# A post-norm decoder block: weight preparation regrouped, base products in own banks, new engine orders

## What was changed

- The V third of the QKV weights, the projection weights and the base weights are loaded to tiles that are idle at the start (`x1`, `x2`, `o_nat`, `on_b`), and the constants, the biases and the weights have separate semaphores.
- The Q and K thirds are turned before batch 0, the V third in a stage `early`, the projection in a stage `late` after the first products of batch 0, the router and base weights in `base_turn` inside batch 0's attention. The `wo` and LoRA weights are loaded after batch 0's context; TensorE waits for them in `b4`.
- Batch 0's QKV products alternate between PSUM banks 0, 2 and 3; the first three have no `keep_on` before them, and each of the others waits for the write of the one three before it.
- In the last batch, the base products go to banks 2 and 3; three of the four groups are issued ahead of `c2_gates`, whose `keep_on` is gone. The LoRA product is a stage of its own. The last batch's output leaves in two transfers, one for each token tile.
- The stage orders of all engines, before, in and after the loop, are new. Among them: the score and value stages `b3_s` 0 to 2 and `b3_w` 0 and 1 of a batch are now at the end of an iteration, and part of `c2` in the next one.

```diff
-        router_nat = x2[0:E, 0, :]
+        router_nat = o_fb[0:E, 0:2, :].rearrange("p a b -> p (a b)")
...
+        raw_v = [x1[:, :, :], x2[:, :, :]]
+        raw_proj = [as_rows(o_nat), as_rows(on_b)]
+        raw_base = raw_v
...
+        def ff_bank(b, t):
+            return 2 + t if isinstance(b, int) and b == NB - 1 else 1
+        def nat_bank(b, w):
+            return (0, 2, 3)[w] if isinstance(b, int) and b == 0 else 0
...
+            for n in range(2):
+                sp.dma_start(raw[n], rows(d["L0_attn_qkv_w"], 4 * n, 4)).then_inc(raw_in[n].sem, 16)
+            x_load(0)
+            for n in range(2):
+                sp.dma_start(raw_v[n], rows(d["L0_attn_qkv_w"], 8 + 2 * n, 2)).then_inc(v_in.sem, 16)
+            sp.dma_start(cf[:, :], d["const_f"]).then_inc(cf_in.sem, 16)
+            sp.dma_start(cb[:, P:], d["const_b"][:, P:CB]).then_inc(cb_in.sem, 16)
+            sp.dma_start(qkv_bias[:, :], row(d["L0_attn_qkv_b"]).to_broadcast([P, 3 * C])).then_inc(bias_in.sem, 16)
+            for n in range(2):
+                sp.dma_start(raw_proj[n], rows(d["L0_attn_proj_w"], 2 * n, 2)).then_inc(proj_in.sem, 16)
...
+            for dst, src in early_loads[:2]:
                 sp.dma_start(dst, src).then_inc(w_in.sem, 16)
+            sp.wait_ge(signed.sem, 2)
+            sp.wait_ge(summed.sem, 2)
+            sp.dma_start(wq_raw, d["L0_xattn_Wq"].rearrange("(k p) n -> p k n", p=P)).then_inc(mix_in.sem, 16)
+            for dst, src in early_loads[2:]:
+                sp.dma_start(dst, src).then_inc(w_in.sem, 16)
+            sp.wait_ge(turned.sem, 3)
+            for n, w in enumerate(("Wsk", "Wk")):
+                sp.dma_start(wk_raw[:, n * KT:(n + 1) * KT, :],
+                             d["L0_xattn_" + w].rearrange("(k p) n -> p k n", p=P)).then_inc(mix_in.sem, 16)
+            for n, w in enumerate(("Wsv", "Wv")):
+                sp.dma_start(wkv[:, 2 + n, :, :], d["L0_xattn_" + w].rearrange("(k p) n -> p k n", p=P)).then_inc(wv_in.sem, 16)
             def late(b):
-                raw_load(4)
-                sp.dma_start(router_nat[:, :], d["L0_ffn_router_w"]).then_inc(rout_in.sem, 16)
-                loads = [(wkv[:, 2 + n, :, :], d["L0_xattn_" + w].rearrange("(k p) n -> p k n", p=P))
-                         for n, w in enumerate(("Wsv", "Wv"))]
-                loads += [(lora_b[:, :], d["L0_ffn_lora_B"].rearrange("e r n -> (e r) n"))]
+                sp.wait_ge(signed.sem, 4)
+                sp.wait_ge(summed.sem, 4)
+                for n in range(2):
+                    sp.dma_start(raw_base[n], rows(d["L0_ffn_base_w"], 2 * n, 2)).then_inc(base_in.sem, 16)
+                sp.dma_start(router_nat, d["L0_ffn_router_w"]).then_inc(rout_in.sem, 16)
...
+            for n in range(2):
+                act.wait_ge(raw_in[n].sem, 16)
+                act.activation(sgn[n], raw[n], ACT.Sign).then_inc(signed.sem, 1)
+            def turned_keep(n):
                 act.wait_ge(turned.sem, n + 1)
                 act.activation(qkv_sign[:, :, n * C:(n + 1) * C].rearrange("p k (j o) -> p k j o", j=4),
                                ps[:, 2 * n:2 * n + 2, :].bitcast(BF16).rearrange("p b (k j o) -> p (b k) j o", k=2, j=4),
                                ACT.Copy).then_inc(kept.sem, 1)
+            turned_keep(0)
+            turned_keep(1)
+            act.wait_ge(v_in.sem, 32)
+            for n in range(2):
+                act.activation(sgn[0][:, 2 * n:2 * n + 2, :], raw_v[n], ACT.Sign).then_inc(signed.sem, 1)
+            def early(b):
+                turned_keep(2)
             def late(b):
+                act.wait_ge(proj_in.sem, 32)
+                for n in range(2):
+                    act.activation(sgn[1][:, 2 * n:2 * n + 2, :], raw_proj[n], ACT.Sign).then_inc(signed.sem, 1)
+            def base_keep(b):
+                if not (isinstance(b, int) and b == 0):
+                    return
                 act.wait_ge(turned.sem, 5)
...
-                    ins = norm_apply(z_c, rs_c, 0, z_c, t)
-                ins.then_inc(y_here.sem, 1)
+                    norm_apply(z_c, rs_c, 0, z_c, t).then_inc(y_here.sem, 1)
...
+            for n in range(2):
+                pe.wait_ge(signed.sem, n + 1)
+                sign_turn(n)
+            pe.wait_ge(zeroed.sem, 3)
             pe.wait_ge(kept.sem, 1)
-            for _ in range(8):
-                pe.matmul(bank(1), eyeb, bc("sel"), start=True, stop=True)
-            pe.wait_ge(kept.sem, 2)
-            pe.wait_ge(summed.sem, 4)
-            pe.matmul(bank(3)[:, 0:4], ones, abs_sums[:, :], start=True, stop=True).then_inc(total.sem, 1)
...
+            for n in range(2):
+                pe.wait_ge(signed.sem, n + 1)
+                sign_turn(n)
+            pe.wait_ge(zeroed.sem, 3)
             pe.wait_ge(kept.sem, 1)
-            for _ in range(8):
-                pe.matmul(bank(1), eyeb, bc("sel"), start=True, stop=True)
-            pe.wait_ge(kept.sem, 2)
-            pe.wait_ge(summed.sem, 4)
-            pe.matmul(bank(3)[:, 0:4], ones, abs_sums[:, :], start=True, stop=True).then_inc(total.sem, 1)
-            pe.wait_ge(kept.sem, 3)
-            pe.wait_ge(pkept.sem, 1)
-            pe.wait_ge(scaled.sem, 5)
-            pe.wait_ge(w_in.sem, W_IN)
-            pe.wait_ge(zeroed.sem, 3)
+            def early(b):
+                pe.wait_ge(signed.sem, 4)
+                sign_turn(2)
+                pe.wait_ge(cf_in.sem, 16)
+                pe.wait_ge(summed.sem, 4)
+                pe.matmul(bank(1)[:, 0:4], ones, abs_sums[:, 0:4], start=True, stop=True).then_inc(total.sem, 1)
+                pe.wait_ge(cb_in.sem, 16)
             def late(b):
+                pe.wait_ge(signed.sem, 6)
+                sign_turn(3)
+            def proj_total(b):
+                if not (isinstance(b, int) and b == 0):
+                    return
+                pe.wait_ge(kept.sem, 3)
+                pe.wait_ge(summed.sem, 6)
+                pe.matmul(bank(4)[:, 0:2], ones, abs_sums[:, 4:6], start=True, stop=True).then_inc(total.sem, 1)
+            def base_turn(b):
+                if not (isinstance(b, int) and b == 0):
+                    return
+                pe.wait_ge(pkept.sem, 1)
+                pe.wait_ge(scaled.sem, 4)
                 pe.wait_ge(rout_in.sem, 16)
                 for k in range(KT):
-                    mm = pe.transpose(bank(4)[:, k * E:(k + 1) * E], router_nat[0:E, k * P:(k + 1) * P], eye[0:E, 0:E])
+                    mm = pe.transpose(bank(5)[:, k * E:(k + 1) * E], router_nat[0:E, k * P:(k + 1) * P], eye[0:E, 0:E])
                 mm.then_inc(turned.sem, 1)
                 pe.wait_ge(kept.sem, 4)
-                pe.wait_ge(raw_in[0].sem, 48)
+                pe.wait_ge(base_in.sem, 32)
                 for k in range(KT):
                     for j in range(4):
-                        mm = pe.transpose(bank(4 + k)[:, j * P:(j + 1) * P], raw[0][:, j, k * P:(k + 1) * P], eye)
+                        mm = pe.transpose(bank(4 + k)[:, j * P:(j + 1) * P], raw_base[j // 2][:, j % 2, k * P:(k + 1) * P], eye)
                 mm.then_inc(turned.sem, 1)
                 pe.wait_ge(kept.sem, 5)
...
-                pe.wait_ge(late_in.sem, LATE_IN)
...
-                    keep_on(b, 0, 3)
-                    if n == 0:
+                    if isinstance(b, int) and b == 0:
+                        pe.wait_ge(kept.sem, min(n, 2) + 1)
+                        if n == 0:
+                            xq_here(pe, b)
+                        if n >= 3:
+                            keep_on(b, 0, 3)
+                            nat_here(pe, b, n - 2)
+                    elif n == 0:
                         xq_here(pe, b)
                     else:
                         nat_here(pe, b, n)
                     for k in range(KT):
-                        mm = pe.matmul(bank(0), xq_t[:, k, t * P:(t + 1) * P], qkv_sign[:, k, w * C:(w + 1) * C],
+                        mm = pe.matmul(bank(nat_bank(b, w)), xq_t[:, k, t * P:(t + 1) * P], qkv_sign[:, k, w * C:(w + 1) * C],
...
+                    if isinstance(b, int) and b == 0:
+                        pe.wait_ge(pkept.sem, 1)
+                        pe.wait_ge(kept.sem, 5)
...
             def b4(b, t, n):
+                if isinstance(b, int) and b == 0:
+                    pe.wait_ge(late_in.sem, LATE_IN)
...
             def c2_gates(b):
-                keep_on(b, NB - 1, 15)
                 gm_here(pe, b)
                 for t in range(T):
                     mm = pe.transpose(bank(1)[:, t * P:(t + 1) * P], gm[:, t, :], eye)
...
             def c2(b, t, half):
                 if half == 0:
-                    if t == 0:
+                    if isinstance(b, int) and b == NB - 1:
+                        x2t_here(pe, b)
+                        ob_read(pe, b)
+                    elif t == 0:
                         gmt_here(pe, b)
                     else:
                         zc_here(pe, b, 1)
```

(121 more changed lines are left out.)

259 lines of the change are left out of this document (110 added, 149 removed).

## The program it belongs to

```python
# 1: 16 heads of 32; heads attend to each other within a token; bitlinear QKV and projection
w_scale = max(mean(abs(w)), 1e-5);  w_q = sign(w)
x_scale = max(max(abs(x), axis=-1), 1e-5);  x_q = round(x / x_scale * 127)
bitlinear = x_q @ w_q.T * (x_scale * w_scale / 127) + b
# chunks of 128 tokens:
attn = softmax(einsum('blhd,blgd->blhg', q, k) * scale)
out = attn @ v + q @ kv_state;  kv_state = kv_state * decay + k.T @ v
y = bitlinear(rmsnorm(out) * norm_w, proj_w, proj_b)

# 2: 32 query heads, 8 key heads of 16; two key sources, causal window of 64, ALiBi
q = concat([ctx, x]) @ Wq
k, v = x @ Wk, x @ Wv;  ssm_k, ssm_v = ctx @ Wsk, ctx @ Wsv
wei = softmax(where(mask, q @ concat([ssm_k, k]).T / 4 + bias, -inf))
y = (wei @ concat([ssm_v, v])) @ Wo

# 3: base linear plus top 2 of 8 LoRA experts of rank 16
base = x @ base_w.T + base_b
gate = top2(softmax(x @ router_w.T + router_b)), renormalized
y = base + 2.0 * ((x @ lora_A) * gate) @ lora_B
```

## Baseline

| | |
|---|---|
| Time, median of three | 990.68 us (988.96 to 991.64) |
| The profiled execution: time, span | 988.25 us, 986.4 us |
| TensorE busy | 831.1 us, 84% of the span |
| VectorE, ScalarE, GpSimd busy | 520.7, 325.1, 85.7 us |
| Mean granted TensorE clock | 0.98 |
| DMA | 27.08 MB |
| Chain that ended last | TensorE 60%, ScalarE 15%, VectorE 14%, issue 6% |

### Profiler output for the unedited kernel

How to read it: one execution, slowest core, us unless ns; L and a number is a source line. 1 busy time by engine, 2 the same in 40 slices (tenths; PEclk the granted TensorE clock), 3 DMA queues, 4 the chain that set the end, 5 groups by cost and what they waited for, 6 DMA issues and landing times.

```text
span 986.4 us, 22679 instructions
## 1 busy us (share of the span) xinstructions
PE 831.1 (84%) x10257; PEld 522.6 (53%) x10257; DVE 520.7 (53%) x1058; ACT 325.1 (33%) x420; POOL 85.7 (9%) x103
## 2 busy tenths in 40 slices
PE   3678687888998899889998899889987988798985
PEld 2345466346644585358644674458544754374342
DVE  4345448443874567544854387445844481425222
ACT  5142221434225321543134422532154313230420
POOL 1101101100210021000300021001100010010010
PEclk9799999999999999999999999999999999899999
DMA  8910100000002000100010000200000000000000
GB/s 317 206 51 23 43 3 1 23 23 3 1 2 65 2 2 1 44 23 2 2 44 22 3 2 1 65 2 2 1 23 23 2 1 1 22 2 1 1 22 22
DMA packets 18815, 27.08 MB, mean 27 GB/s; under 512 B 5400, under 2 KB 7576, under 8 KB 18720
## 3 DMA queue, kind: packets, MB, share of 16 engines
q1 hardware_dynamic: 18432, 24.84, 8.5%
q10 hardware_dynamic: 288, 0.80, 0.2%
HBM read 21.44 MB, written 4.19 MB: 26 GB/s over the span
## 4 chain that ended last, share of the span: by engine, by line
PE 60%; ACT 15%; DVE 14%; issue 6%; SPq 2%; DMA 2%; POOL 1%; ACTq 0%; POOLq 0%; DVEq 0%
ACT p_b L700 9%; PE ps L1040 7%; PE ps L1074 6%; PE ps L963 5%; PE ps L1113 5%; DVE max_b L1352 4%; PE ps L946 4%; PE ps L1005 4%; PE ps L981 3%; PE ps L800 2%; SPq L458 2%; PE ps L1049 2%; PE ps L873 2%; PE ps L971 1%; PE ps L852 1%
## 5 line engine op out<-in xcount | busy, mean ns | idle before, releaser
L700 ACT ACTIVATE p_b<-ps 128x2048 f32<-128x2048 f32 x64 | 106.5, 1664 | 102.3 <-PE ps L1049 102.3
L1352 DVE TENSOR_REDUCE max_b<-ps 128x4 f32<-128x768 f32 (+2 forms) x160 | 106.0, 711 | 39.3 <-PE ps L1019 34.1
L1040 PE MATMUL ps<-q_b,k_b 32*128 32x512 f32 (+1 forms) x512 | 66.7, 591 | 26.1 <-ACT p_b L700 23.5
L1005 PE MATMUL ps<-k_b,q_b 32*128 32x192 f32 (+2 forms) x1024 | 56.3, 334 | 21.2 <-DVE max_b L1352 15.7
L1378 DVE STREAM_TRANSPOSE o_nat<-ps 128x512 f32<-128x512 f32 x32 | 21.0, 695 | 96.7 <-PE ps L1065 96.7
L1074 PE MATMUL ps<-wo,o_fb 128*128 128x512 f32 x128 | 62.9, 630 | 4.0 <-DVE o_fb L1394 4.0
L1065 PE MATMUL ps<-p_b,v_b 128*32 128x256 f32 (+1 forms) x1024 | 61.7, 358 | 2.7 <-ACT p_b L700 2.0
L1113 PE MATMUL ps<-base_t,x_t 128*128 128x512 f32 x128 | 62.6, 615 | 1.3 <-DVE x L1457 0.9
L1005 PEld LDWEIGHTS ps<-k_b,q_b 32*128 32x128 f32 x1024 | 39.2, 184 | 45.8 <-DVE max_b L1352 28.4
L946 PE MATMUL ps<-c_t,wq 128*128 128x256 f32 x256 | 61.8, 386 | 1.7 <-DVE nat L1234 0.9
L1252 DVE TENSOR_REDUCE max_a<-ps 128x8 f32<-128x1024 f32 x32 | 37.7, 1220 | 48.2 <-PE ps L852 48.2
(11 more groups left out here) (184 smaller groups left out, 1437.1 us busy)
## 6 DMA issues: line engine op xcount, KB each, us to landing
x_in<-x SPq DMA_DIRECT2D x8, 512.0 KB, 4.3
p_b<-ctx SPq DMA_DIRECT2D x8, 512.0 KB, 3.6
y<-x SPq DMA_DIRECT2D x8, 512.0 KB, 3.0
p_b<-L_attn_qkv_w SPq DMA_DIRECT2D x3, 1024.0 KB, 6.7
p_b<-L_xattn_Wq SPq DMA_DIRECT2D x1, 2048.0 KB, 11.0
p_b<-L_attn_proj_w SPq DMA_DIRECT2D x1, 1024.0 KB, 5.5
p_b<-L_ffn_base_w SPq DMA_DIRECT2D x1, 1024.0 KB, 10.6
wo<-L_xattn_Wo SPq DMA_DIRECT2D x8, 128.0 KB, 9.5
```

Source lines behind the costliest of these rows:

```text
L700: act.activation(p_b[:, j % 2, :, 0:cols], ps[:, 4:8, 0:cols], ACT.Exp, scale=DB ** -0.5).then_inc(pb_here.sem, 1)
L1005: pe.matmul(bank(4 + r)[:, (i % 2) * N:(i % 2) * N + 2 * n * S], q_b[strip[r], i, :, :].rearrange("p h q -> p (h q)"), k_b[strip[r], half, ...
L1040: pe.matmul(bank(4 + r)[:, 0:nb * P], k_b[strip[r], half, 2 * j:2 * j + 2, :, :].rearrange("p c s k -> p (c s k)"), q_b[strip[r], 2 * j:2 ...
L1352: ins = dve.tensor_reduce(max_b[:, half, 0, i:i + k, 2 * n:2 * n + 2], ps[:, 4 + 2 * n:6 + 2 * n, :].rearrange("p r (i n) -> p i r n", i=2 ...
```

## Expected

The prediction took VectorE's writes and transposes to limit the start and TensorE, busy 177 of 200 us, the middle. Its sum was 990.7 - 13 (start) - 6 (end) - 4 (middle) = 967.7; it predicted 967 us, 8 in 10 between 953 and 980.

## Timing with the edit

Change in run time: -4.8%.

The changed kernel takes 941.19 us (median of four, 940.1 to 942.53), against 990.18 us for the kernel before beside it. The ratio is 0.9515, with a 95% interval of 0.9488 to 0.9543, so 49 us are gone where 24 were forecast. The time lies outside the range. All times here are medians of fast executions; in the experiment with the old orders a fourth, slow one took 1,645 us and is left out.

A forecast was written before the change was run, and what follows sets the result against it.

The forecast's parts named there:

- the term for the middle: Eight batches between start and end: new orders win back part of some 11% idle TensorE time; 4 us booked, least surely.
- scores started before the next iteration: Middle: the second attention's scores, started early, fill waits for exponentials and maxima; within the 4 us for the whole middle.
- The start: Before batch 0's attention: first QKV product at 23 us, last natural-layout write near 34, some 17 us earlier, net 13.
- The limit that the prediction named: Start: six writes and six transposes, at 0.75 and about 1 us, limit VectorE, so the last write comes near 34 us.
- 13 us net: Start: some 17 us earlier, less 4 us for projection and base weight work now inside batch 0's attention.
- base products ahead of the gates: Last batch: three quarters of 7.4 us of base products replace filler during the expert choice; net 6 us for the end.
- The slower side: Loop: orders make five iterations each wait 6 us longer, 30 against 19 us saved, about 1,000 us; slower given 0.03.

## Review

### Why the prediction was wrong about the middle and near at the ends

The main cause of the measured outcome is the new order of stages on all engines. With the start and the end changed and the old orders in between, the kernel took 968.3 us, and with the new orders 941.2 us: 27 of 49 us. An iteration of the loop fell from 107.7 to 104.2 us, because TensorE waits less for the exponentials.

The step that failed is the term for the middle. The prediction said that TensorE's idle share of 11% could be won back only in part, and booked 4 us for eight batches; 27 us were measured. The sign was right, and the mechanism in part. The prediction said that scores started before the next iteration would fill the waits for exponentials and maxima. The waits for the exponential of the second attention, `p_b`, were filled. Those for `p_a`, of the first attention, were filled by the value projection, a move that the prediction did not name; and the waits for the maxima, `max_b`, grew. The size had no sum behind it: an idle share of 11% over the whole middle bounds the gain and does not give it. The waits one by one were in the profile: 11.4 us for `p_b` and 8.3 us for `p_a` in four iterations, 4.9 us per iteration, each at a place with independent products nearby. The changed kernel has 1.0 us of them left, and 1.2 us per iteration ahead of the turns of v are gone too. Some was given back. The transposes of `x1` now stand earlier in TensorE's order and wait 2.5 us more per iteration (10.7 against 0.9 us in four), `nat` costs a new wait of 1.3 us, and `max_b` 1.2 us more. With the smaller waits, TensorE's idle time fell by 1.8 us per iteration as the trace has it, and by some 2.7 us if the four products of an iteration that have no record there are counted as busy. The rest of the 3.5 us is shorter busy time; which lines gave it was not tried.

That a filled wait is worth about its length was shown in both directions. In the kernel before, a reorder of TensorE's list alone that puts 1 us of q's products in each of two waits of 1.11 us per iteration, and opens one of 0.48 us, took 10.3 us off. In the changed kernel, taking base products out of such a wait opened 1.55 us per iteration and cost 7.8 us. The Trainium skill, "Perfetto Trace Analysis", section "Optimization Strategy", says to find the gaps on the engine that matters and what each of them waits for. The traces agree, with 10.3 us for two gaps filled in each iteration.

The wait for `p_a` was worth more than its length. Opened again in the changed kernel, it cost 28.7 us for six waits of 2.1 us, since TensorE's clock, already at 0.50 since the wait of 2.7 us for `x1`, stayed there for 13.7 us, and 2.8 us per iteration were added to the busy time. With five products that nobody reads in the wait, the kernel took 952.6 us and 17 us were back. In the kernel before, the wait of 2.1 us had no such wait ahead of it. In two of the four iterations the clock was 1.00 after it, and in the other two at 0.50 for 3.4 us, as two stretches around it show:

```profile
330.00:335.00 5.00, 2.92 (x104) 2.52 (x96) 1.91 (x7) 3.73 (x4) 0.69 (x1) 1.00 0.02 5
441.00:446.00 5.00, 4.54 (x72) 3.81 (x72) 1.30 (x2) 3.75 (x6) 0.00 (x0) 0.67 0.01 3
```

So the price of 29 us belongs to this wait at its new place, and is no part of the 27 us.

The start was near the forecast. The first QKV product was forecast at 23 us and came at 21.2; the last natural-layout write was forecast to begin near 34 and began at 28.3 us, and with the old orders at 30.9, 19.6 us earlier than before where 17 were booked. The limit that the prediction named, six writes and six transposes on VectorE, did not hold: three of the transposes came behind the last write. Some came back, as base weights, projection signs and their copies now lie in batch 0's attention: with the old orders 14.8 us were left at batch 0's second attention, 4.8 us less, where 4 were booked, and 11.8 us at the last batch's. 13 us net was booked. The Trainium skill, "Perfetto Trace Analysis", section "Matmuls", advises to rotate independent groups through PSUM banks so that the reads of one overlap the products of the next. The trace agrees in direction: with three banks, batch 0's last groups begin about 1.5 us apart (24.21, 25.73 and 27.24 us), where the first three were 3.0 and 2.3 us apart with one. But TensorE's clock was at 0.50 until 34.7 us in the kernel before, so how much of this is the banks' is not shown.

At the end, 6 us were booked for the base products ahead of the gates; from batch 7's last division to the last add it is 27.9 instead of 34.0 us, 6.1 us. The terms that the prediction gave make less: 5.55 us of base products and 0.85 us of waiting, less gates 1 to 2 us later, are 4.4 to 5.4 us. The gates' transposes came only 0.2 us later (6.08 us after the start of the second tile's router products, against 5.86), and with that the terms give 6.2 us. From the last add to the end of the span there are 0.75 us less, a term that the prediction left out; the output now leaves in two transfers, which was not tried by itself.

The slower side, orders that make each iteration wait 6 us longer, did not come: no wait grew by more than 2.5 us per iteration. It was no idle rival, though. With the value projection behind the value products, one move in one engine's list, an iteration took 4.9 us more.

### What to carry to other kernels

Where one engine is busy 89% of the time, list its waits one by one over one iteration, with the number of times, and ask of each which independent work could stand in it. A change of one engine's list was worth 10 us here, and such a sum is a better estimate than a share of the idle time, if the waits that the move opens are taken off: 4.9 us per iteration were filled here, and 3.5 us arrived. A stretch of work larger than the wait can be cut: 1 us of products in each of three places did more than 2 us in one of them.

### What the runs showed of the hardware

A second wait close behind a first cost more than twice its own length: 4.9 us per iteration for 2.1 us. About the end of a wait of 2.7 us, which followed one of 1.3 us, the granted clock fell to 0.50 and was back after 3.4 or 6.8 us; with a second wait of 2.1 us in the slow stretch it stayed at 0.50 for 13.7 us, and an iteration had 2.8 us more of busy time for the same products. With five products that nobody reads in the second wait, 1.1 us of work, it was at 0.50 for 3.4 us again.

A shorter wait can lower the clock too. In the kernel before, it fell to 0.50 for 3.4 us about the end of the wait of 2.1 us for `p_a` in two of four iterations, and with q's products in the waits for `p_b` in all four. The Trainium skill, "TensorE: Matmul & The Clock Gate", section "HAM oscillation — how this bites in real kernels", describes a loop whose wait recurs every round, so that each round starts slow. The trace agrees, once per iteration here, and with waits for ScalarE instead of a transfer.
